# Attention over heads: the next chunk's queries and keys are loaded between the two pairs of rotation stores

**Profile.** One profiled execution on the slowest core, in us unless ns is written; L12 is line 12 of the kernel. 1 busy time (PEld: TensorE's weight loads), 2 busy tenths in 40 slices (PEclk: granted clock), 3 DMA queues, 4 the chain that ended last, 5 costly groups with the idle time before them and its releaser, 6 DMA issues. The chain is left out here.

```text
span 6118.2 us, 169541 instructions
## 1 busy us (share of the span) xinstructions
PE 5480.8 (90%) x63596; PEld 3161.8 (52%) x63596; DVE 3789.3 (62%) x6796; ACT 2732.2 (45%) x5442; POOL 871.9 (14%) x667
## 2 busy tenths in 40 slices
PE   6599999999997896899999999987989798967889
PEld 3235555555553564255555555544656455634445
DVE  5698888989891316788888888823234562234422
ACT  1047777777775122176767777771222111111211
POOL 1497920000000013000000000000123110021100
PEclk9779999999998898699999999998999899978889
DMA  5412210100101215101001010003110111035610
GB/s 179 139 58 75 75 41 21 32 30 23 34 6 57 85 45 163 39 20 34 26 27 31 22 34 20 20 18 105 38 38 7 67 38 43 31 81 123 132 57 28
DMA packets 301665, 327.15 MB, mean 53 GB/s; under 512 B 90704, under 2 KB 262992, under 8 KB 292176
## 3 DMA queue, kind: packets, MB, share of 16 engines
q1 hardware_dynamic: 263504, 276.31, 15.6%
q0 software_dynamic: 4064, 25.18, 1.2%
q10 hardware_dynamic: 33312, 14.95, 1.1%
HBM read 204.43 MB, written 111.42 MB: 52 GB/s over the span
## 5 line engine op out<-in xcount | busy, mean ns | idle before, releaser
L357 DVE TENSOR_REDUCE a_piece_max<-a_first_ps 128x1 f32<-128x512 f32 (+3 forms) x4608 | 2643.3, 641 | 492.0 <-PE a_first_ps L240 459.3
L329 ACT ACTIVATE a_exps<-a_second_ps 128x512 f32<-128x512 f32 (+3 forms) x4608 | 2242.0, 567 | 1111.5 <-PE a_second_ps L240 1107.8
L240 PE MATMUL a_first_ps<-a_k_rows,a_q_rows 96*32 96x512 bf16 (+3 forms) x18432 | 2065.1, 378 | 138.9 <-DMA a_v_cols<-v_cols 99.0
L240 PE MATMUL a_second_ps<-a_q_rows,a_k_rows 98*32 98x512 bf16 (+3 forms) x18432 | 1895.0, 365 | 37.1 <-ACT a_exps L329 26.3
L276 PE MATMUL a_acc_ps<-a_exps,a_v_cols 128*32 128x512 f32 (+3 forms) x9216 | 1246.7, 561 | 2.6 <-issue 2.2
L240 PEld LDWEIGHTS a_first_ps<-a_k_rows,a_q_rows 96*32 96x32 bf16 x18432 | 686.3, 96 | 778.8 <-DVE a_piece_max L357 401.8
L240 PEld LDWEIGHTS a_second_ps<-a_q_rows,a_k_rows 98*32 98x32 bf16 x18432 | 738.1, 97 | 595.3 <-ACT a_exps L329 274.6
L1040 PE MATMUL f_up_ps<-f_xt,f_wi 128*128 128x512 f32 x896 | 409.7, 600 | 6.3 <-DMA f_bias_out<-in_L_ffn_down_bias_dram 6.3
L276 PEld LDWEIGHTS a_acc_ps<-a_exps,a_v_cols 128*32 128x32 f32 x9216 | 358.6, 110 | 99.4 <-ACT a_exps L329 5.0
L894 POOL MEMSET m_spread<- 16x256 f32 x2 | 0.6, 302 | 2817.0 <-POOLq L2241 2817.0
L1051 PE MATMUL f_y_ps<-f_wd,f_act_t 128*128 128x256 f32 x1792 | 392.1, 379 | 0.0
(11 more groups left out here) (227 smaller groups left out, 4739.5 us busy)
## 6 DMA issues: line engine op xcount, KB each, us to landing
v_cols<-p_v_tiles SPq DMA_DIRECT2D x16, 1024.0 KB, 6.8
a_v_cols<-v_cols SPq DMA_DIRECT2D x32, 512.0 KB
f_raw<-x SPq DMA_DIRECT2D x32, 512.0 KB, 4.5
q_parts<-p_parts SPq DMA_DIRECT2D x32, 384.0 KB, 2.7
k_parts<-p_parts SPq DMA_DIRECT2D x32, 384.0 KB, 2.7
a_q_rows<-q_parts SPq DMA_DIRECT2D x32, 384.0 KB
a_k_rows<-k_parts SPq DMA_DIRECT2D x32, 384.0 KB
x<-f_y SPq DMA_DIRECT2D x24, 512.0 KB, 3.2
```

The costliest lines, as they stand in the source:

```text
L240: done = pe.matmul(out[c:c + 32], left[:, c:c + 32], right, start=start, stop=stop, tile_position=(0, c))
L329: nc.scalar.activation(exps[:, t % NE, start:BANK], second_ps[:, t % NS, start:BANK], ACT.Exp, scale=HD ** -0.5).then_inc(exp_ready, 1)
L357: nc.vector.reduce_max(piece_max[:, qt, piece:piece + 1], first_ps[:, j % FS, 0:width], AX.X).then_inc(first_read, 1)
```

**Old kernel.**

| what | before |
|---|---|
| median of 3 runs | 6129.4 us (6126.48 to 6133.82) |
| the profiled execution's own time | 6120.13 us |
| its span | 6118.2 us |
| TensorE (PE) busy | 5480.8 us, 90% of the span |
| VectorE (DVE) busy | 3789.3 us, 62% |
| ScalarE (ACT) busy | 2732.2 us, 45% |
| GpSimd (POOL) busy | 871.9 us, 14% |
| 5524.0 to 5573.1 us, one turn of the loop: PE busy | 39.36 of 49.10 us |
| the same stretch: DVE, ACT, POOL busy | 22.18, 9.81, 8.69 us |
| the same stretch: share of the DMA engines | 0.57 |

**Computes.**

```python
q = x @ Wq + bq
kv_latent = x @ Wdown + bdown
kv = kv_latent @ Wup + bup
q = q.reshape(B, T, H, Dh)
kv = kv.reshape(B, T, H, 2 * Dh)
k, v = jnp.split(kv, 2, axis=-1)
q = apply_rope(q)
k = apply_rope(k)
att = jnp.einsum('bthd,btgd->bthg', q, k) / jnp.sqrt(jnp.float32(Dh))
att = jax.nn.softmax(att, axis=-1)
out = jnp.einsum('bthg,btgd->bthd', att, v)
out = out.reshape(B, T, D)
return out @ Wout + bout
```

**Modification.** The operands of chunk `it + 1` are loaded after the two stores of rotated keys of chunk `it + 2` and ahead of its two stores of rotated queries. The semaphores that count finished stores are split by the parity of the chunk, so that the wait ahead of the loads counts the stores of its own chunk alone; GpSimd's waits for a free buffer are rewritten for them.

```diff
--- before.py
+++ after.py
@@ -1618,7 +1618,7 @@
         w_loaded, constants_set, partners_made = st.sem("w_loaded"), st.sem("constants_set"), st.sem("partners_made")
         unit_ready = st.sem("unit_ready")
         read = {"act": st.sem("unit_read_act"), "dve": st.sem("unit_read_dve")}
-        rotation_made, rotation_stored = st.sem("rotation_made"), [st.sem("rotation_stored0"), st.sem("rotation_stored1")]
+        rotation_made, rotation_stored = st.sem("rotation_made"), [[st.sem(f"rotation_stored{n}{b}") for b in range(2)] for n in range(2)]
         values_stored = [st.sem("values_stored0"), st.sem("values_stored1")]
         qk_loaded, values_loaded = [st.sem(f"qk_loaded{i}") for i in range(2)], [st.sem(f"values_loaded{i}") for i in range(2)]
         scores_ready, max_made, shifted, exp_made = st.sem("scores_ready"), st.sem("max_made"), st.sem("shifted"), st.sem("exp_made")
@@ -1702,11 +1702,11 @@
                 m = r % 2
                 sp.wait_ge(rotation_made, done + 1)
                 sp.dma_start((k_dram, q_dram)[r // 2][m * P:(m + 1) * P, n * CHUNK:(n + 1) * CHUNK],
-                             rotated[:, done % 2, :]).then_inc(rotation_stored[done % 2], DMA)
+                             rotated[:, done % 2, :]).then_inc(rotation_stored[n % 2][r % 2], DMA)
 
             def load_queries_keys(n):
                 for b in range(2):
-                    sp.wait_ge(rotation_stored[b], (n + 1) * 2 * DMA)
+                    sp.wait_ge(rotation_stored[n % 2][b], (n // 2 + 1) * 2 * DMA)
                 if n:
                     sp.wait_ge(scores_ready, n * BLOCKS)
                 for i in range(TOKENS):
@@ -1749,10 +1749,14 @@
                 if 0 <= it < CHUNKS:
                     load_residual(it)
                 if it + 2 < CHUNKS:
-                    for r in range(4):
-                        store_rotated(it + 2, r)
+                    store_rotated(it + 2, 0)
+                    store_rotated(it + 2, 1)
                 if 0 <= it + 1 < CHUNKS:
                     load_queries_keys(it + 1)
+                if it + 2 < CHUNKS:
+                    store_rotated(it + 2, 2)
+                    store_rotated(it + 2, 3)
+                if 0 <= it + 1 < CHUNKS:
                     load_values(it + 1)
                 if 2 <= it + 4 < CHUNKS:
                     load_raw(it + 4)
@@ -1781,8 +1785,10 @@
                 done = 4 * n + r
                 b = done % 2
                 pool.wait_ge(read["dve"], count[ROTATED[r] + "_partner", n][1])
-                if done >= 2:
-                    pool.wait_ge(rotation_stored[b], done // 2 * DMA)
+                if r >= 2:
+                    pool.wait_ge(rotation_stored[n % 2][b], (n // 2 * 2 + 1) * DMA)
+                elif n:
+                    pool.wait_ge(rotation_stored[(n - 1) % 2][b], ((n - 1) // 2 + 1) * 2 * DMA)
                 pool.tensor_tensor(rotated[:, b], rot_a[:, b], rot_b[:, b], ALU.add).then_inc(rotation_made, 1)
 
             def add_bias(n):
```

**Forecast.** A chain through the loads, with no engine full, was taken to bound the attention stage. Idle 63.4 us less 7 x 3.6 gave 38 us, the upper estimate was 63; taking 50 us gave 6079 us, range 6064 to 6097.

**Outcome.** Change in run time: -1.1%.

The changed kernel takes 6063.4 us (median of 4 runs, 6051.4 to 6068.7) against 6131.6 us before (4 runs, 6126.5 to 6137.6): a ratio of 0.9886, with a 95% interval of 0.9867 to 0.9904. That is 68 us less. The profiled execution of the changed kernel took 6068.7 us, 5.3 us above its median; that of the kernel before, 6120.1 us, lay 11.5 us under its own.

A forecast was written before the change was run, and what follows sets the result against it.

The forecast's parts named there:

- What bounds the stage: Attention over heads, about 5376 to 5860 us: no engine is full; a chain through the loads sets the pace.
- Early loads find the data there before TensorE is free: Turn read: loads begin near 5543.2, data there near 5559, before TensorE is free at 5564.2; 63.4 us idle in seven waits.
- Late query stores cost nothing: Loop turns: rotated-query stores fall some 2 us behind the loads, but what reads them runs a turn later.
- The raw rows come forward too: Loop turns: raw rows move up by up to 10 us, with statistics and first exponentials, giving back some remaining wait.
- The price of ScalarE's copy: Latent projection after first scores: waits some 3.6 us for the transposed input's copy, in each of seven turns.
- 63 us as the upper estimate: Attention stage: the gain is at most the idle time before the first scores, 63.4 us in seven waits.
- the 50 us forecast: Attention stage: gain taken between 38 and 63 us, as earlier raw rows give back some of the remaining wait.
- the lower estimate: Attention stage: gain of at least 38 us, from 63.4 less 7 x 3.6 us for ScalarE's copy.

**Why the prediction was right in kind and short in size.**

**The main cause.** In SyncE's list the loads of the next chunk's queries and keys stood behind two stores of rotated queries, the second of which waits for a late projection; in the turn read, the buffers had been free for 15 us. With the loads ahead of those stores, TensorE's idle time for the keys fell from 63.4 us in seven waits to 3.9 us in two, and the raw rows behind the loads in the list went out 9.5 us earlier in the turns read. The time fell from 6131.6 to 6063.4 us. In a second comparison, with the order of before under the new semaphores, that idle time was 68.5 us against 4.2 us with the change.

**What bounds the stage: right.** The prediction said that a chain through the loads sets the pace and no engine is full. VectorE, ScalarE and GpSimd were busy in the stage for as long as before, within 1 us, and TensorE lost at most 10 us of busy time, while the stage shortened by 52 us from the first trace of before to that of the change, and by 69 us in the second pair (the order of before under the new semaphores, and the changed kernel again).

**Early loads find the data there before TensorE is free: right.** It had the loads issued right behind the last scores. They were issued 0.6 us after them, and in the turn read the next scores started without a wait. Two waits of about 2 us stayed, at the first chunk and at the eighth.

**Late query stores cost nothing: right.** They went out behind the loads, the first at once after them, and among the waits of the stage after the change none is for a store of rotated queries or keys. The new semaphores cost nothing either: alone, with the order of before, they gave a ratio of 1.0004 (0.9994 to 1.0013).

**The raw rows come forward too: right, and larger than it was given.** The prediction counted them as something that gives back part of a remaining wait. They are a necessary half. Timed beside 6126.5 us before and 6062.1 us with the whole change, the kernel with queries and keys early but the raw rows loaded some 8 us later in a turn took 6103.1 us, 41 us more than with the whole change; TensorE's wait for the first exponentials rose from 7.1 to 44.9 us. With the raw rows early and queries and keys late, it took 6107.8 us, 19 us less than before. TensorE needs both: operands for the scores, and VectorE past its statistics so that the scores can be shifted. The values and tables came forward too, but TensorE waits for the values in neither trace, and VectorE's wait for tables, nearly all of it one wait ahead of the loop, is 16.4 us before and 15.1 us after.

**The price of ScalarE's copy: mis-sized.** The prediction took off 3.6 us in each of seven turns, 25.2 us in all, for the copy of the transposed input behind ScalarE's eight stores. Its own rows give 2.9 us (the copy ends at 5569.1, and the scores would end at 5566.2); the other 0.7 us has no row. The trace after has 13.1 us in seven waits, and 1.5 us of those stand in the projections ahead of the loop and stood there before. So 11.6 us were lost, in five turns (3.65, 2.66, 1.77, 1.39 and 2.11 us). In the first of the seven turns the copy was ready in time, and in the last there is no projection left to make.

**63 us as the upper estimate: wrong, and this is the step that failed.** The prediction bounded the gain by the idle time ahead of the scores in a single trace, 63.4 us, and took 50 us between 38 and 63. The medians fell by 68 us, and by 64 us when both kernels were timed again. The range ended at 6064 us, and 6063.4 us lies just below it. Two things were outside that bound. One is that the gap is not a constant: the same order of loads showed 63.4 us in one trace and 68.5 us in another, and the stage 468.5 and 478.5 us. The other is that terms which the bound put at nothing moved too. The pair of traces with medians 66.4 us apart adds up as follows (us, order of before under the new semaphores against the changed kernel):

| term | before the change | after | difference |
|---|---|---|---|
| ahead of the first scores, whole stretch | 83.4 | 69.9 | -13.5 |
| of it: idle for the first keys | 11.7 | 2.7 | -9.0 |
| from the first scores on, whole stretch | 395.1 | 339.7 | -55.4 |
| of it: idle for keys | 56.8 | 1.5 | -55.3 |
| of it: idle for ScalarE's copy | 0 | 13.1 | +13.1 |
| of it: idle for the first exponentials | 13.7 | 7.1 | -6.6 |
| of it: TensorE busy | 292.9 | 286.1 | -6.8 |

The idle time for keys in the second stretch is the total of each trace less that of the first chunk (68.5 less 11.7, and 4.2 less 2.7); that for the copy is 1.5 and 14.6 us less the 1.5 us ahead of the loop. The four parts of the second stretch make -55.6 of the -55.4 us. The wait for exponentials and the matmuls' own time, together 13.4 us, make up for the copy, so in this pair the gain is about the whole gap and not two thirds of it. How much of the matmuls' own time belongs to the change is not settled: traces with the same order differ in it by 3.0 us (289.9 and 292.9 us with the order of before) and 1.9 us (288.1 and 286.1 us with the change). In the first pair of traces the same two terms came to 1.7 and 1.9 us, and the stage was 52.0 us shorter, which would have fitted the 50 us forecast. Even there the 50 us came near by luck: the copy was priced 13.6 us too high, and the 12 us added to the lower estimate for the raw rows, where the wait for exponentials gave back 1.7 us, nearly make up for it. Why one execution has longer gaps than another stays open.

A rule of the Trainium skill bears on the cause. The page DMA: Bandwidth & Descriptors (Rules for kernel authors) advises to issue a DMA early, compute, and wait on its semaphore late. This case agrees: with the same sixteen loads issued 0.6 us and not 15.1 us after their buffers came free (in the turns read), TensorE's wait for them went from 63.4 to 3.9 us.

**What to carry to other kernels.**

In an engine's list that issues DMAs in order, a store that waits for late work holds up every load behind it, however long the load's own buffers have been free (here 15.1 us); compare the time at which the buffer comes free with the time of the issue. Before a gap is priced, list everything else that the same late issue holds back: here the raw rows were the second half, and either half alone gave 19 to 23 us of 64. Read a gap from more than one execution where you can, since an upper bound from a single trace is no bound.

**What the runs showed of the hardware.**

The granted clock of TensorE moves between its two levels inside a turn. Two stretches of the changed kernel, right behind the 2.7 us wait for the copy and in dense work 24 us earlier (granted clock third from the end):

```profile
5554.10:5557.50 3.40, 3.40 (x8) 0.72 (x8) 3.16 (x11) 0.00 (x0) 0.00 (x0) 0.54 0.60 157
5530.10:5532.00 1.90, 1.90 (x9) 0.90 (x8) 0.82 (x3) 0.59 (x1) 0.40 (x1) 1.00 0.89 133
```

```profile
5530.05 1.88 PE L1833 MATMUL a_unit_ps<-a_xt,a_wq 128*128 128x512 f32 x4
...
5554.05 3.49 PE L1830 MATMUL a_unit_ps<-a_xt,a_w_down 128*64 128x512 f32 x4 [2.66 <-ACT a_xt L561]
```

Four matmuls of 512 columns took 3.49 us at a granted clock of 0.54, near the lower level of 1.2 GHz, after the scores and a 2.7 us wait, and 1.88 us at 1.00, the full 2.4 GHz, in dense work. The Trainium skill's page TensorE: Matmul & The Clock Gate (Part 1: The HAM clock gate) describes the throttled state as the default, which activity lifts; the full clock in the dense stretch agrees. The length of the wait alone does not tell the level. In the second trace of the changed kernel the same four matmuls behind the copy took 1.93 us at 1.00 after a wait of 3.03 us, and 3.37 us at 0.55 after one of 1.66 us:

```profile
5629.90:5633.10 3.20, 3.20 (x4) 0.72 (x4) 1.97 (x10) 0.00 (x0) 0.00 (x0) 0.55 0.75 194
5672.40:5674.20 1.80, 1.80 (x8) 0.40 (x8) 0.00 (x0) 0.38 (x1) 0.00 (x0) 1.00 0.38 87
```

```profile
5629.87 3.37 PE L1830 MATMUL a_unit_ps<-a_xt,a_w_down 128*64 128x512 f32 x4 [1.66 <-ACT a_xt L561]
...
5672.30 1.93 PE L1830 MATMUL a_unit_ps<-a_xt,a_w_down 128*64 128x512 f32 x4 [3.03 <-ACT a_xt L561]
```

From the first scores to the end of the stage the mean granted clock rose from 0.86 to 0.91 with the change, and from 0.85 to 0.92 in the other pair of traces; TensorE's busy time there fell by 1.9 and by 6.8 us. Part of that may be what the higher clock gives back, but no run here shows how much: with the order of before alone two traces differ by 3.0 us in it, and the kernel with only the raw rows early had less still at a lower clock (282.8 us at 0.88).
